# The first mixture of experts on 256 tokens sorted by expert, instead of every expert on every token

## The edit

The two streams stay as they are everywhere but in the first mixture. There the 256 tokens of the core are put into the order of their experts and each expert is applied to a span of 128 sorted positions that begins where its tokens begin. The begin is known only on the chip, so eight of the nine spans stand at addresses from registers. Expert 0's span is at a fixed place; a ninth span covers a second half of an expert that begins early, with weights that ScalarE copies from a register address. A later span overwrites what an earlier one left beyond its own tokens. Bias comes as a product of the expert's one-hot column with the bias rows in three bf16 parts. The result is transposed and multiplied back to the tokens' order.

Two more things change: function tables are loaded by hand at chosen places of ScalarE's list (`load_table`), and TURNS and HUMS are new for the whole kernel.

```diff
@@ sorted_pe: order, spans, way back
+            pe.wait_ge(*at("r_step", 8))
+            nc.tensor.matmul(slots_psum, ones_bf[:, :], below[:, 0, :, :], start=True, stop=False)
+            pe.wait_ge(*streams[1].at("L0_ffn")("r_step", 7))
+            nc.tensor.matmul(slots_psum, ones_bf[:, :], below[:, 1, :, :], start=False, stop=False)
+            nc.tensor.matmul(slots_psum, before_bf, picks[:, :, 0:E0], start=False, stop=True).then_inc(slot_psum, 1)
...
+            for other in streams:
+                pe.wait_ge(*other.at("L0_ffn")("xn_ready", 1))
+                pe.wait_ge(placed, PLACED["place%d" % other.i])
+                ins = nc.tensor.matmul(streams[1].bank[3][:, 0:TOKENS], other.xn, Sorted.place[:, other.i, :],
+                                       start=(other.i == 0), stop=(other.i == NB - 1))
...
+            pe.wait_ge(placed, PLACED["begins"])
+            _, from_ = nc.values_load_multi_w_load_instructions(
+                begins[0:1, 0:E0], engines=[mybir.EngineType.PE], min_val=0, max_val=TOKENS,
...
+        def windows(begins):
+            return [(0, slice(0, S)), (E0, bass.ds(begins[0], S))] + [(e, bass.ds(begins[e], S)) for e in range(1, E0)]
...
+            def window_pe(dst, part, b, window):
+                e, at_ = window
+                ins = nc.tensor.matmul(dst[:, at_], expert_w(e, part, b), Sorted.xT[:, at_], start=True, stop=True)
+                if e == E0 - 1:
+                    ins.then_inc(z.sem["f_psum"], 1)
...
+            for b in range(NBLK):
+                if b:
+                    pe.wait_ge(biased, 2 * b - 1)
+                window_pe(gates_ps, "gate", b, first)
...
+                for n, window in enumerate(others):
...
+                    window_pe(gates_ps, "gate", b, window)
...
+                for window in others:
+                    window_pe(values_ps, "value", b, window)
...
+            for e, at_ in [first] + others:
+                if e == E0:
+                    pe.wait_ge(drawn, DRAWN["w_out"])
+                for b in range(NBLK):
+                    if (e, b) == (0, NBLK - 1):
+                        pe.wait_ge(*at("f_ready", NBLK))
+                    ins = nc.tensor.matmul(out_ps[:, at_], expert_w(e, "out", b), Sorted.hT[:, b, at_], start=(b == 0),
+                                           stop=(b == NBLK - 1))
+            ins.then_inc(z.sem["ye_psum"], 1)
...
+            pe.wait_ge(drawn, DRAWN["yT"])
+            for g in range(NB):
+                nc.tensor.transpose(y_psum[g], Sorted.yT[:, g, :], ident).then_inc(sorted_psum, 1)
...
+        def return_pe(pe, z):
+            y = z.bank[3][:, 0:D]
+            pe.wait_ge(drawn, DRAWN["yT"])
+            nc.tensor.matmul(y, Sorted.picks_T[:, z.i, :], pair_bias("out", 0), start=True, stop=False)
...
+            nc.tensor.matmul(y, Sorted.back[:, 0, z.i, :], Sorted.y[:, 0, :], start=False, stop=False)
+            pe.wait_ge(drawn, DRAWN["y1"])
+            nc.tensor.matmul(y, Sorted.back[:, 1, z.i, :], Sorted.y[:, 1, :], start=False, stop=True).then_inc(z.sem["y_psum"], 1)
@@ sorted_act: spare weights, one activation of 256 columns a block
+            def spare_act(a, n):
+                at_, _ = WAT["L0f_x"]
+                nc.scalar.copy(Sorted.spare_w[:, a:a + n], w_all[:, bass.ds(from_ + (at_ + a), n)]).then_inc(drawn, 1)
...
+            from_ = act.value_load(begins[0:1, E0:E0 + 1], min_val=0, max_val=(E0 - 1) * X0)
...
+                nc.scalar.activation(Sorted.sg, Sorted.gate, ACT.Tanh, scale=0.5).then_inc(z.sem["sg_ready"], 1)
@@ picks_dve and sorted_dve: seven to eight small steps a stream, then twelve on the sorted order
+            nc.vector.tensor_tensor(shares[:, :, :], slots_psum, picks[:, :, 0:E0], ALU.mult).then_inc(placed, 1)
+            done("shares")
+            nc.vector.tensor_reduce(slot_of[:, :], shares[:, :, :], AX.X, ALU.add).then_inc(placed, 1)
+            done("slot_of")
+            for i in range(NB):
+                nc.vector.tensor_scalar(Sorted.place[:, i, :], Sorted.slots, slot_of[:, i:i + 1], None,
+                                        ALU.is_equal).then_inc(placed, 1)
...
+            nc.vector.tensor_copy(begin, begin_psum).then_inc(placed, 1)
+            done("begin")
+            nc.vector.tensor_scalar(is_early, begin, float(S), None, ALU.is_le).then_inc(placed, 1)
...
+            nc.vector.tensor_scalar(begins[:, 0:1], latest, float(S), None, ALU.add).then_inc(placed, 1)
+            nc.vector.tensor_copy(begins[:, 1:E0], begin[:, 1:E0]).then_inc(placed, 1)
@@ tables
+        def load_table(func):
+            nc.scalar.preload_act_table(func)
+            table.append(func)
...
+                    if t == QUARTERS - 1 and c is HEADS["L1_xattn"] and z.i == 0:
+                        load_table(ACT.Gelu)
+                        yield
...
+            for t in range(QUARTERS):
+                weigh(t)
                 yield
+            if z.i == 0:
+                load_table(ACT.Gelu_apprx_tanh)
+                yield
```

More of the change, by code:

```diff
@@ L163 @@
 }
+SORTED = dict(r_step=1, f_psum=2 * F0 // 128, sg_ready=F0 // 128, f_ready=F0 // 128, ye_psum=1)
 BLOCKS = list(PER)
 NAMES = sorted({k for d in PER.values() for k in d})
[L166 to L170, removed]
+BASE = [{}, {}]
+for _i in range(NB):
+    _sum = {n: 0 for n in NAMES}
+    for _b in BLOCKS:
+        BASE[_i][_b] = dict(_sum)
+        for _k, _v in merged(PER[_b], SORTED if _b == "L0_ffn" and _i == 0 else {}).items():
+            _sum[_k] += _v
 X_DONE = _sum["x_done"]
+TOKENS, SLOTS = NB * S, NB * S + S
+PARTS = 3
+PAIRS = 2 * F0 + D
+FLAT = E0 * PAIRS // 128
 NAMED = ("L0_attn", "L0_attn_ff", "L0_xattn", "L0_ffn", "L1_ffn_weights", "L1_attn", "L1_xattn", "L1_ffn", "L2_attn",
@@ L359, in at @@
             def at(self, block):
-                return lambda name, k: (self.sem[name], BASE[block][name] + k)
+                return lambda name, k: (self.sem[name], BASE[self.i][block][name] + k)
         streams = [Stream(i) for i in range(NB)]
+        class Sorted:
+            tokens = streams[0].p_flat[:, 0:5 * SLOTS].rearrange("p (i n) -> p i n", i=5)
+            xT, hT = tokens[:, 0, :], tokens[:, 1:5, :]
+            spare_w = streams[0].pT_flat[:, 0:X0]
+            expert_of = streams[0].pT_flat[0:PARTS * E0, X0:X0 + TOKENS // 2].bitcast(BF16)
+            place = streams[1].p_flat[:, 0:2 * TOKENS].rearrange("p (z n) -> p z n", z=NB)
+            place_bf = streams[1].p_flat[:, 2 * TOKENS:3 * TOKENS].bitcast(BF16).rearrange("p (z n) -> p z n", z=NB)
+            back = streams[1].p_flat[:, 3 * TOKENS:5 * TOKENS].rearrange("p (g z s) -> p g z s", g=NB, z=NB)
+            yT = streams[1].p_flat[:, 5 * TOKENS:6 * TOKENS].rearrange("p (g s) -> p g s", g=NB)
+            y = streams[1].p_flat[:, 6 * TOKENS:7 * TOKENS].rearrange("p (g d) -> p g d", g=NB)
+            picks_T = streams[0].pT_flat[0:PARTS * E0, X0 + TOKENS // 2:X0 + TOKENS].bitcast(BF16).rearrange("p (z s) -> p z s", z=NB)
+            bias = streams[1].pT_flat.rearrange("p (b n) -> p b n", b=F0 // 128)
+            gate, value = [z.val.rearrange("p i s -> p (i s)") for z in streams]
+            sg = streams[0].sg.rearrange("p i s -> p (i s)")
+            raw = hidden[:, 0:PARTS * FLAT].rearrange("p (k c) -> p k c", k=PARTS)
+            raw_bf = hidden[:, PARTS * FLAT:PARTS * FLAT + PARTS * FLAT // 2].bitcast(BF16).rearrange("p (k c) -> p k c", k=PARTS)
+            pairs_bf = hidden[0:PARTS * E0, 4 * S:4 * S + PAIRS // 2].bitcast(BF16)
+            slots = hidden[:, 7 * TOKENS:8 * TOKENS]
         block = ctx.enter_context(nc.Block())
@@ L385, in _ @@
                 sp.dma_start(w_all[:, a:z], io["w"][:, a:z]).then_inc(come, 16)
+            sp.wait_ge(pairs_split, 2 * PARTS - 1)
+            for k in range(PARTS):
+                sp.dma_start(Sorted.pairs_bf[k * E0:(k + 1) * E0, :].rearrange("e (q c) -> e q c", c=FLAT),
+                             Sorted.raw_bf[:, k, :]).then_inc(pairs_in, 16)
             sp.dma_start(qw, io["qw"]).then_inc(lora_in, 16)
@@ L583, in steps_pe, with of_table @@
                 yield
+        table = []
+        def load_table(func):
+            nc.scalar.preload_act_table(func)
+            table.append(func)
+        def of_table(func):
+            assert table[-1] is func
+            return func
         def steps_act(act, c, at, z):
@@ L909, in expert0 @@
-        def expert0(e, b, part):
-            a = e * X0 + {"gate": F0, "value": 0, "out": 2 * F0}[part] + b * 128
-            return w("L0f_x", a, a + 128)
-        def expert3(e, b, part):
-            a = e * X3 + {"gate": 0, "value": F3, "out": 2 * F3}[part] + b * 128
-            return w("L3f_x", a, a + 128)
-        MIX = {"L0_ffn": Mixture("L0_ffn", "L0f_rw", expert0), "L3_ffn": Mixture("L3_ffn", "L3f_wg", expert3)}
+        PLACED = {n: i + 1 for i, n in enumerate((
+            "shares", "slot_of", "place0", "place1", "begin", "is_early", "count", "weights", "early", "latest", "overflow", "begins",
```

(275 more changed lines are left out.)

278 lines of the change are left out of this document (132 added, 146 removed), and 42 rows, old and new, of tables (COLS, TURNS).

## The program it belongs to

```python
def _L0_ffn_ref(x, router_w, router_b, w1, b1, w2, b2):   # x: tokens x 128, w1: 8 x 128 x 1024, w2: 8 x 512 x 128
    logits = jnp.einsum('bsd,de->bse', x, router_w) + router_b
    probs = jax.nn.softmax(logits, axis=-1)
    top1 = jnp.argmax(probs, axis=-1)
    out = jnp.zeros_like(x)
    for i in range(E):
        h = jnp.einsum('bsd,df->bsf', x, w1[i]) + b1[i]
        a, g = jnp.split(h, 2, axis=-1)
        y = jnp.einsum('bsh,hd->bsd', a * jax.nn.sigmoid(g), w2[i]) + b2[i]
        out = out + jnp.where((top1 == i)[..., None], y, 0.0)
    return out
...
x = x + _L0_ffn_ref(_layernorm(x, axis=-1), L0_ffn_router_w, ...)
x = x + _L1_attn_ref(_layernorm(x, axis=-1), L1_attn_Wq, ...)
```

## Baseline

| what | value |
|---|---|
| time, median of 3 runs | 246.93 us |
| time of the profiled execution, first to last instruction, slowest core | 243.2 us |
| the same of all cores | 242.3 to 243.2 us |
| TensorE busy | 229.8 us (95%) |
| VectorE busy | 162.4 us (67%) |
| ScalarE busy | 140.3 us (58%) |
| DMA, mean | 72 GB/s |
| chain that ended last | TensorE 67%, VectorE 18%, ScalarE 4%, issue 4%, DMA 3% |

### Profiler output for the unedited kernel

One profiled execution on the slowest core, in us unless ns is written; L12 is line 12 of the kernel. 1 busy time (PEld: TensorE's weight loads), 2 busy tenths in 40 slices (PEclk: granted clock), 3 DMA queues, 4 the chain that ended last, 5 costly groups with the idle time before them and its releaser, 6 DMA issues.

```text
span 243.2 us, 5749 instructions; the slowest of 8 cores (242.3 to 243.2 us)
## 1 busy us (share of the span) xinstructions
PE 229.8 (95%) x2169; PEld 175.6 (72%) x2169; DVE 162.4 (67%) x538; ACT 140.3 (58%) x402; POOL 39.6 (16%) x92
## 2 busy tenths in 40 slices
PE   7989899999999999799999999889999998989996
PEld 3456467899999985475787645546887874759995
DVE  5275996656876658977853456988599245667555
ACT  3555573678878925786845334856258565326331
POOL 3063500000000011003013231001434320110000
PEclk9999999999999999999999999899999999999999
DMA  6999999600000029200000000000000000000000
GB/s 135 331 304 334 324 312 332 224 0 0 3 1 4 0 65 375 81 3 3 3 4 0 3 0 0 0 3 0 4 0 3 0 3 0 1 0 4 0 3 22
DMA packets 3921, 17.52 MB, mean 72 GB/s; under 512 B 563, under 2 KB 1459, under 8 KB 3126
## 3 DMA queue, kind: packets, MB, share of 16 engines
q1 hardware_dynamic: 3894, 17.16, 21.9%
HBM read 17.02 MB, written 0.13 MB: 71 GB/s over the span
## 4 chain that ended last, share of the span: by engine, by line
PE 67%; DVE 18%; ACT 4%; issue 4%; DMA 3%; POOL 2%; SPq 1%; DVEq 0%; ACTq 0%; POOLq 0%
PE ps L960 9%; PE ps L934 9%; PE ps L961 9%; PE ps L548 5%; PE ps L540 4%; DVE smx L619 4%; DVE p L623 3%; PE ps L430 3%; DMA small<-in_small 3%; PE ps L442 2%; PE ps L1419 2%; PE ps L506 2%; POOL rstd L411 2%; PE ps L1407 2%; PE ps L1172 1%
## 5 line engine op out<-in xcount | busy, mean ns | idle before, releaser
L411 POOL TENSOR_TENSOR rstd<-mv,neghalf 128x1 f32<-128x1 f32 x34 | 18.7, 551 | 146.5 <-DVE mv L407 140.7
L960 PE MATMUL ps<-xnT,w_all 128*128 128x128 f32 x192 | 37.9, 279 | 0.0
L961 PE MATMUL ps<-xnT,w_all 128*128 128x128 f32 x192 | 37.1, 275 | 0.0
L934 PE MATMUL ps<-w_all,hT 128*128 128x128 f32 x192 | 30.2, 276 | 0.0
L960 PEld LDWEIGHTS ps<-xnT,w_all 128*128 128x128 f32 x192 | 29.2, 192 | 0.9 <-issue 0.4
L961 PEld LDWEIGHTS ps<-xnT,w_all 128*128 128x128 f32 x192 | 29.1, 192 | 0.0
L1000 ACT ACTIVATE sg<-ps,gate_half 128x128 f32<-128x128 f32 x64 | 24.1, 377 | 8.6 <-PE ps L961 8.1
L430 PE MATMUL ps<-zeros_bf 128*128 128x512 bf16 x93 | 28.5, 382 | 0.0
L934 PEld LDWEIGHTS ps<-w_all,hT 128*128 128x128 f32 x192 | 25.6, 192 | 0.4 <-DVE acc L1105 0.4
L1058 DVE SCALAR_TENSOR_TENSOR hT<-sg,val 128x128 f32<-128x128 f32 x64 | 16.8, 287 | 11.3 <-ACT val L1001 11.0
L1001 ACT ACTIVATE val<-ps,cols 128x128 f32<-128x128 f32 x64 | 24.2, 379 | 0.0
(11 more groups left out here) (307 smaller groups left out, 432.4 us busy)
## 6 DMA issues: line engine op xcount, KB each, us to landing
w_all<-in_w SPq DMA_DIRECT2D x4, 1536.0 KB, 17.9
w_all<-in_w SPq DMA_DIRECT2D x1, 3076.0 KB, 11.0
w_all<-in_w SPq DMA_DIRECT2D x1, 2048.0 KB, 30.3
w_all<-in_w SPq DMA_DIRECT2D x5, 256.0 KB, 22.8
w_all<-in_w SPq DMA_DIRECT2D x1, 768.0 KB, 27.8
w_all<-in_w SPq DMA_DIRECT2D x1, 512.0 KB, 6.4
wide_bias<-in_wide_bias SPq DMA_DIRECT2D x1, 384.0 KB, 7.0
wt<-in_qw SPq DMA_DIRECT2D x1, 384.0 KB, 23.1
```

The costliest lines, as they stand in the source:

```text
L411: nc.gpsimd.tensor_tensor(z.rstd, z.mv[:, 1:2], neghalf[:, :], ALU.pow).then_inc(z.sem["rstd"], 1)
L934: ins = nc.tensor.matmul(z.bank[3][:, 0:D], z.hT[:, e % 2, b, :], m.weights(i, "out"), start=(b == 0), stop=(b == m.nb - 1))
L960: nc.tensor.matmul(gate_ps, m.weights(j, "gate"), z.xnT, start=True, stop=True)
L961: nc.tensor.matmul(value_ps, m.weights(j, "value"), z.xnT, start=True, stop=True).then_inc(z.sem["f_psum"], 1)
```

## On the chip

New time over old: 0.9675, so faster.

| | before | after |
|---|---|---|
| time, median | 245.95 us (4 runs) | 240.27 us (4 runs, 236.11 to 241.52) |
| ratio, with its 95% interval | 1 | 0.9675 (0.9599 to 0.975) |
| span of the cores at full granted clock, median | 242.8 us | 234.2 us (233.8 to 234.6) |
| instructions, TensorE | 2169 | 2040 |
| busy in the profiled execution: TensorE, VectorE, ScalarE | 229.8, 162.4, 140.3 us | 222.6, 151.6, 114.5 us |

The kernel is 3.25% faster, about 8.0 us of 246. The ratio is taken from the fast runs alone, of the changed kernel those of 236.11 and 239.37 us, while the medians of all four runs lie 5.7 us apart. Single cores now and then are granted less than the full clock of TensorE, and the time is that of the slowest core.

The account below looks back on a forecast made before the run. TensorE was taken to bound the first mixture. The sum was -19 + 7.5 + 2 + 2 = -7.5 us, then perhaps 1 us lost and 1 to 2 us gained: 239 us, range 230 to 250 us.

Parts of the forecast that it names:

- TensorE bounds the mixture and 192 products become 108, 19 us: First mixture: TensorE busy for all 44.00 us; 192 products of 128 columns become 108, removing about 19 us.
- A serial stretch of 7 to 8 us between the second stream's last addition and the first span: Before the first mixture's spans: statistics, power step, router steps, slots and placements in series, 7 to 8 us.
- A way back of about 2.5 us, against an addition alone: After the spans: copy, transposes, copy, products and one addition in series, about 2.5 us, against an addition alone before.
- the way to the other side: In the spans: address arithmetic makes products 0.36 instead of 0.23 us, kernel about 251 us; slower by over 1%, chance 0.17.
- Bias and ordering products cost about 2 us more: First mixture: bias and ordering products add about 2 us of TensorE.
- The streams lose about 1 us behind the mixture because they enter the next attention together: Behind the first mixture: the streams enter the next attention together, which costs perhaps 1 us.
- Tables and new order, 1 to 2 us of gain together, since no load stands on the chain of waits: Whole kernel: 1.28 us table loads made ahead of need, with a new order of steps, gain 1 to 2 us together.

## Looking back

### Why the forecast was right

The forecast was 239 us from 246.93, 7.9 us less. Measured were medians of 240.27 and 245.95 us, and by the ratio of 0.9675 about 8.0 us less; cores at full clock gained 8.6 us. The main cause of the outcome is the 84 products of 128 columns that TensorE no longer makes, worth 18.5 us, of which 9.9 us are given back for the sort, the way back and all else that changed. A run of the changed kernel with seven of its nine spans worked twice, 192 products as before, shows it: its cores took 252.7 us instead of 234.2, and the kernel before takes 242.8.

The direction and the main term were right. That the sum came out so near is in part luck: terms that were missing and terms that were too large cancelled each other, and the tables were worth more than forecast.

Point by point:

- *TensorE bounds the mixture and 192 products become 108, 19 us.* Right: 84 x 0.220 us = 18.5 us. The stretch of products went from 46.3 to 27.3 us, and the 0.5 us beyond the products is other work in it.
- *A serial stretch of 7 to 8 us between the second stream's last addition and the first span.* Near, a little too large: the addition ends at 45.4 us, and the first span's products begin at 52.3, 6.9 us later; the spans that need copied weights begin at 53.3. It was to begin with statistics and the power step, and these run beside it. With constants for all register addresses the kernel was 0.75 us faster, which is the share of the register reads.
- *A way back of about 2.5 us, against an addition alone.* Right: 2.7 us from the last product to the end of the last addition, against 0.75 us before for the two additions.
- *Address arithmetic makes each product 0.36 instead of 0.23 us, and the kernel is slower (the way to the other side).* It did not happen: with register addresses and with constants nine products take 2.01 us, 0.223 us each, and constants saved 0.75 us in all. The page "TensorE: Matmul & The Clock Gate" of the Trainium skill, on engine queue depths in the section "Architectural detail: the array is 16× 32×32, not 1× 128×128", says that TensorE's queue can pull weight loads ahead of products in flight; the trace fits, with weight loads busy for 25.26 of 27.30 us under products busy for 26.60 us, which shows that they overlap and not in which order they were issued.
- *Bias and ordering products cost about 2 us more.* They cost no term of their own. The bias products are busy for 1.2 us within the 27.3 us, and the three ordering steps of TensorE take 1.9 us of the 6.9 us.
- *The streams lose about 1 us behind the mixture because they enter the next attention together.* This step failed: 0.3 us were lost there. The loss lies ahead of the mixture. The second stream's addition ended at 45.4 us instead of 43.5, 1.9 us later, and the old kernel had begun its products at 42.5 us, 1 us before that addition ended; together 2.9 us that no term of the forecast had. The terms add up: -19.0 (the stretch of products) + 6.9 (serial stretch) + 2.0 (way back) + 2.9 (later start) = -7.2 us; the two traces have -7.3.
- *Tables and new order, 1 to 2 us of gain together, since no load stands on the chain of waits.* The size fits the traces, 1.5 us gained at the end of the kernel and 1.2 us net behind the mixture, but the reason is wrong. One load of 1.28 us stands on the chain of waits before, at 202.38 us, and one after, at 206.56 us. Left to the automatic places, the changed kernel took 3.8 us more at full clock, with four loads on its chain; in the time of the slowest core its whole gain was gone (ratio to the kernel before 0.9973, 0.9931 to 1.0014), and only 14 of 80 core spans kept the full clock. Loading by hand in the kernel before, behind the last use of each table, also put four loads on the chain and cost 1.8 us. So the hand-placed loads are no gain by themselves, but the new order needs them. The page "ScalarE: Activation LUTs" of the Trainium skill, in the section "What ACT_TABLE_LOAD costs", gives 1.28 us for the load and about 1.4 us more for a drain. The trace agrees with the first (1.28 us) and shows nothing of the second: the load begins within 0.02 us of the end of the instruction ahead of it, and ScalarE's next instruction begins within 0.02 us of the load's end.

Why the streams reach the mixture 1.9 us later is known in part, from the traces and not from a run. In the new order of VectorE's steps the first stream's normalisation stands behind the second stream's statistics, which wait for TensorE; it starts at 24.34 instead of 23.12 us, and the first stream's attention scores at 26.45 instead of 25.49 us. That is about 1.0 us. The five new VectorE steps at 26 to 27 us were the obvious cause, and leaving four of them out moved neither the arrival (40.31 against 40.32 us for the first stream) nor the time by more than 0.2 us. The other 0.9 us stays open. The order of steps was not tried by itself, nor can the 1.2 us behind the mixture be divided between tables and order.

The median of 240.27 us lies above what cores at 234.2 us give, about 236 us: in three of four runs one core of the eight was granted less than the full clock (0.964 to 0.978) and took 237.6 to 239.7 us.

### What to carry to other kernels

Where one engine is busy for the whole of a stretch, price a removal by the spacing of its instructions there, then charge the new serial steps in full, since nothing covers them when two streams are joined; here 18.5 us of products went for about 10 us of sort, way back and later start. What a stretch gives per product holds only until the next engine is reached: three spans fewer gave 0.153 instead of 0.220 us each. A table load moved ahead of its user is moved in front of something else, so its place has to be chosen with the order of the engine's list, and after each change the chain of waits tells how many loads stand on it: one in the two fast kernels, four in the two whose loads did not fit their order.

### What was not expected of the hardware

Products at addresses from registers ran at the same spacing as those at fixed ones, 0.223 us each in both.

TensorE's granted clock fell on some cores and not on others that had been as busy in the 3 us before. In the same execution of the changed kernel, windows of core 1 and then of core 5:

```profile
141.00:144.00 3.00, 2.24 (x10) 0.71 (x8) 1.94 (x8) 1.31 (x2) 0.97 (x2) 1.00 0.00 0
144.00:147.00 3.00, 2.63 (x11) 2.10 (x11) 2.25 (x7) 1.49 (x5) 0.45 (x1) 0.60 0.00 0
...
153.00:161.00 8.00, 8.00 (x51) 3.83 (x53) 7.03 (x23) 4.13 (x8) 0.00 (x0) 0.50 0.01 2
```

```profile
141.00:144.00 3.00, 2.27 (x10) 0.71 (x8) 1.94 (x8) 1.34 (x2) 0.97 (x2) 1.00 0.00 0
144.00:147.00 3.00, 2.60 (x15) 1.54 (x15) 2.70 (x11) 1.46 (x5) 0.45 (x1) 1.00 0.00 0
```

Both did the same from 141 to 144 us, busy for 2.24 and 2.27 of 3 us. From 144 to 147 us core 1 was granted 0.60 of the full clock on average and from there half of it, 1.2 GHz, until about 161 us. It took 239.7 us; core 5 stayed at 2.4 GHz and took 234.3 us. The stretch lies behind the mixture, at the start of layer 2's attention, where TensorE is less busy than around it.
